# Gated cross-attention with a routed feed-forward on one core: three moves in the order of the attention's steps

## The chip, the cores and the metric

The kernel runs on one core of a Trainium2 chip. The metric is the device time of one execution in microseconds (us). A program on the chip drives TensorE (matrix multiply), VectorE, ScalarE, GpSimd and SyncE (here the queue that issues most transfers). Each takes its instructions in the order in which they are written, and they meet through semaphores alone. In the profile's rows they are PE (PEld: its weight loads), DVE, ACT, POOL and SP.

## The reference, cut to what matters

Eight batches of 512 latent rows with 256 features attend to 1024 context rows of the same batch, in 16 heads of 64. A feed-forward part follows in which each row goes to 8 of 64 experts.

```python
lat, ctx = layer_norm(_layernorm(x)), layer_norm(ctx_1024)
q, (k, v) = lat @ Wq, split(ctx @ Wkv)            # 16 heads of 64
k = concat([k1 * cos - k2 * sin, k2 * cos + k1 * sin])
attn = softmax(clip(q @ k.T * 64 ** -0.5, -11, 11))
x = x + tanh(g_xattn) * ((attn @ v) @ Wo + bo)

xf = _layernorm(x)
scores = sigmoid(xf @ router_w.T)                 # best 4 of 8 groups, then best 8 experts
routed = sum over experts e of c[:, e] * (relu(xf @ up_w[e]) ** 2 @ down_w[e])
shared = relu(xf @ shared_up_w) ** 2 @ shared_down_w
x = x + tanh(g_ffn) * (routed + shared)
```

## The kernel before, in words

There are four stages one behind the other: a setup, the attention, the end of the routing with the shared expert, and the experts. The change lies in the attention (`attention`, from L707), which takes most of the span.

**Pair steps.** Two heads make a pair, so a batch has eight pairs and the program 64. `loop` runs a pair step for each, two batches written out and six in a hardware loop (L807 to L810), and two more steps to drain. In the text "pair 3" is the step with p = 3 of a batch. A step works on three pairs at once: it projects the keys, queries and values of pair g, computes scores, exponentials and weighted values of pair g − 1 ("attend"), and divides and puts out pair g − 2 ("tail"). Each engine's `step` runs through eight positions c = 0 to 7, and within a position its instructions stand in the order of the code. Score tiles, of 128 context rows by 2 heads by 512 latents, are computed two at a time at even positions. To keep precision, the operands of the projections and scores are split in a high part and a remainder, and each product is three matmuls.

**One tile's way.** TensorE writes scores (L895), ScalarE takes the exponential (L1073), GpSimd clips it in place (L1162), VectorE adds the tile to the running sum `e_sum` (L1301, one tile behind the position: tile 1 with tile 0 at position 2, tile 2 at position 3, ..., tile 6 at position 7, tile 7 at position 0 of the next step), and TensorE multiplies tiles with the values (L947). At position 1 TensorE sums the 128 rows of `e_sum` into the denominator (L1012). That matmul waits for the last sum and for both result additions of the step before, as it writes the bank that they read.

**Keys and queries.** At positions 0 and 4 TensorE projects half of the keys into the bank `ps_k` (L908). ScalarE swaps their halves (L1056), VectorE multiplies by cosine and sine at positions 1 and 5 (L1311, L1312), GpSimd adds the two at positions 2 and 6 (L1158). At position 2 TensorE projects the queries into the same bank (L918), ScalarE copies them as their high part behind two exponentials (L1076), and VectorE subtracts the copy from the bank: the queries' remainder (L1317), at position 3 behind the addition of tile 2. The second key projection overwrites the bank and waits for it (L903).

**Output.** VectorE refines the reciprocal of the denominator at position 3 (L1320, L1322), GpSimd scales the raw output with it at positions 4 and 5 (L1166, L1168). TensorE multiplies the first half by `Wo` at position 6 (L1002) and the second at position 0 of the next step (L979), each into the bank `ps_y`, and VectorE adds the result to the rows (`add_result`, L1237): the first half at position 7 behind the addition of tile 6, the second at position 1. L979 waits for the first result addition (L977).

**Routing of the batch before.** `Router` spreads its work over the steps of the next batch. VectorE normalises the rows (L312, pair 2), TensorE turns them in two halves at position 4 of pairs 2 and 3 (L320), computes the logits at position 4 of pair 4 (L340) and the ranks at position 4 of pair 6 (L444 to L450). ScalarE copies the turned rows (L326), takes the tanh between two loads of its function tables (L346 and L1090) and copies the ranks (L456), all at position 5. These TensorE results lie in `ps_y`, between the reciprocal and the output of position 6, so TensorE waits for the reciprocal before them and for ScalarE's copy after them (L982 to L995). VectorE's choice of experts and slots follows at many positions, and part of it in the batch after that. GpSimd also scatters rows of an earlier batch (L1146) and computes the norms' reciprocals (L102). In pair 7 TensorE and ScalarE turn and split the rows and the context of the next batch in six chunks through the values' bank `ps_v` (L877, L1038), and VectorE takes the remainders (L1190). The values are projected into `ps_v` (L933) at positions 4, 6, 7 of pairs 0 and 4, at 0, 2, 4, 6 of pairs 1 and 5, and at 0 of pairs 2 and 6.

```python
                if project and c == 3:
                    dve.wait_ge(s_qe, g + 1)
                    dve.tensor_tensor(q_t[:, jj, 1], ps_k[:], f32(q_t[:, jj, 0]), ALU.subtract).then_inc(s_qlo, 1)
```

Of the kernel before, what the change touches and what calls it, by code (L numbers as in the profile page):

```python
# [706 lines left out]
def attention(nc, pers, rope, ins, wqk_dram, wv_dram, xs_dram, slots_dram, gates_dram, router):  # L707


    with ExitStack() as ctx:  # L710
# [162 lines left out]
        def _(pe):  # L873
# [77 lines left out]
            def step(g, m, c, project, attend, b=None, p=None):  # L951
                jj = m % 2
                att = 1 - jj
                tail = exists(g - 2)
# [27 lines left out]
                if routed(b) and c == 4 and p in (2, 3, 4, 6):  # L982
                    pe.wait_ge(s_rec, g + 1)
                    if p in (2, 3):
                        router.turn(pe, b - 1, p - 2, y_flat)
                    elif p == 4:
                        router.logits(pe, b - 1, y_flat)
                    else:
                        router.rank(pe, b - 1, y_flat)
                if routed(b) and c == 6 and p in (2, 3):  # L990
                    pe.wait_ge(router.copied, (b - 1) * 2 + p - 1)
                if routed(b) and c == 6 and p == 4:
                    pe.wait_ge(router.tanh_done, b)
                if routed(b) and c == 6 and p == 6:
                    pe.wait_ge(router.ranks_kept, b)  # L995

                if c == 6 and tail:
                    pe.wait_ge(s_on, 2 + g * 2 + 1)
                    pe.wait_ge(s_rec, g + 1)
                    pe.wait_ge(wo_loaded[jj], (g - jj) // 2 * 16 + 16)  # L1000
                    for i in range(2):
                        mm = pe.matmul(ps_y[:, i, :], o_n[:, i * P:(i + 1) * P], wo[:, jj], start=True, stop=True)  # L1002
                    mm.then_inc(s_out, 1)

# [25 lines left out]
        def _(act):  # L1030
# [29 lines left out]
            def step(g, m, c, project, attend, b=None, p=None):  # L1060
# [25 lines left out]
                if routed(b) and c == 5 and p in (2, 3):  # L1086
                    router.copy(act, b - 1, p - 2, y_flat)
                if routed(b) and c == 5 and p == 4:
                    router.tanh(act, b - 1, y_flat)
                    act.preload_act_table_set("natural_log_exp_and_others")  # L1090
                if routed(b) and c == 5 and p == 6:
                    router.keep_ranks(act, b - 1, y_flat)
# [91 lines left out]
        def _(dve):  # L1184
# [101 lines left out]
            def step(g, m, c, project, attend, b=None, p=None):  # L1286
                jj = m % 2
                tail = exists(g - 2)
                if c == 1 and exists(g - 3):
                    add_result(g - 1, 1)  # L1290
                if c == 0 and attend:
# [21 lines left out]
                if c == 7 and tail:  # L1313
                    add_result(g, 0)
                if project and c == 3:
# [647 lines left out]
```

## Time and profile before

| | us |
|---|---|
| median of 3 runs | 2515.09 (2514.86 to 2515.58) |
| the profiled execution | 2519.88 |
| its span, first to last instruction | 2518.0 |
| TensorE busy, matmuls | 2174.7 (86%) |
| VectorE busy | 2055.3 (82%) |
| GpSimd busy | 1706.1 (68%) |
| ScalarE busy | 1528.5 (61%) |

The table is of one profiled execution, and busy time is the union of an engine's instructions. A share of the span is a mean over stages with different limits. In rows of the timeline the first number is the start in us from the span's start, the second the duration; idle time of the engine ahead of the instruction, and who ended it, stand in brackets, and neighbouring instructions of one line are merged (x).

### The profile page before, as it was taken

The page shows a single profiled execution, that of the slowest core. Times are in us where ns is not written, and L with a number is a line of the kernel's source. Part 1 is how long each engine was busy: PE and PEld are TensorE (multiplying, and loading weights), DVE is VectorE, ACT ScalarE, POOL GpSimd, SP SyncE. Part 2 cuts the span into 40 slices and gives each one's busy share as a digit, 9 for nine tenths or more (in the row PEclk, how much of TensorE's full clock was granted, in tenths as well). Part 3 has the DMA queues.
Part 4 walks back from the last instruction along what each step waited for, and adds up shares of the span by engine and source line. Part 5 has one row for each costly group of instructions (what it writes and reads, how often), then busy time and mean ns, then how long its engine had stood idle before and what let it go on. Part 6 is the DMA issues. An engine that isn't in the chain of part 4 may idle for free. (4 is left out here: it accounts for less than half of the span.)

```text
span 2518.0 us, 40803 instructions
## 1 busy us (share of the span) xinstructions
PE 2174.7 (86%) x11366; PEld 1322.4 (53%) x11366; DVE 2055.3 (82%) x3507; ACT 1528.5 (61%) x2620; POOL 1706.1 (68%) x1515
## 2 busy tenths in 40 slices
PE   3999999889888988898889889888986989999890
PEld 2554545445444544454445445444543669978770
DVE  4788789978978898899889988988896857788884
ACT  4667666766665666566566656665662337766660
POOL 2776776587758776876787587868774700277776
PEclk9999999999999999999999999999997999999995
DMA  9633433111111111111112111111114447799994
GB/s 341 205 111 133 156 128 132 45 61 43 59 48 63 42 58 58 67 60 50 59 45 70 51 63 43 59 50 61 42 57 145 169 143 260 260 314 326 323 323 132
DMA packets 163061, 305.84 MB, mean 121 GB/s; under 512 B 19762, under 2 KB 99058, under 8 KB 160114
## 3 DMA queue, kind: packets, MB, share of 16 engines
q1 hardware_dynamic: 134706, 235.40, 27.6%
q0 software_dynamic: 24576, 67.14, 8.1%
q8 instruction: 110, 1.80, 0.3%
q14 instruction: 149, 1.22, 0.2%
q10 hardware_dynamic: 3520, 0.27, 0.1%
HBM read 172.99 MB, written 129.76 MB: 120 GB/s over the span
## 5 line engine op out<-in xcount | busy, mean ns | idle before, releaser
L1162 POOL TENSOR_SCALAR e<-e 128x1024 f32<-128x1024 f32 x512 | 633.9, 1238 | 253.7 <-ACT e L1073 199.1
L1301 DVE TENSOR_TENSOR e_sum<-e_sum,e 128x1024 f32<-128x1024 f32 x384 | 590.4, 1538 | 145.0 <-POOL e L1162 144.9
L1073 ACT ACTIVATE e<-scores 128x1024 f32<-128x1024 f32 x512 | 496.8, 1023 | 223.5 <-PE scores L895 211.0
L947 PE MATMUL ps_o<-e,v 128*64 128x512 f32 x2048 | 518.0, 628 | 11.4 <-ACT v L1100 10.6
L895 PE MATMUL scores<-q_t,k_t 64*128 64x512 f32 x3072 | 426.6, 410 | 8.5 <-issue 8.5
L1909 POOL DMA_INDIRECT more<-results_in_blocks,index x256 | 247.1, 965 | 249.5 <-DMA results_in_blocks<-more 166.5
L895 PEld LDWEIGHTS scores<-q_t,k_t 64*128 64x128 f32 x3072 | 271.2, 185 | 259.1 <-issue 212.5
L1056 ACT ACTIVATE k_sw<-ps_k 32x512 f32<-32x512 f32 x512 | 301.0, 588 | 91.2 <-PE ps_k L908 85.4
L1146 POOL DMA_INDIRECT rows_in_blocks<-room,r_index_now x192 | 291.0, 1516 | 44.8 <-issue 43.7
L1158 POOL TENSOR_TENSOR k_c<-k_c,k_sw 128x512 f32<-128x512 f32 x128 | 199.7, 1560 | 131.5 <-DVE k_sw L1312 129.5
L947 PEld LDWEIGHTS ps_o<-e,v 128*64 128x64 f32 x2048 | 128.6, 140 | 250.6 <-issue 227.7
L908 PE MATMUL ps_k<-ctx_t,wqk 128*128 128x512 f32 x768 | 214.5, 415 | 45.3 <-DVE q_t L1317 43.8
L933 PE MATMUL ps_v<-wv,ctx_t 128*128 128x512 f32 x768 | 211.3, 410 | 1.4 <-ACT v L1100 1.4
L908 PEld LDWEIGHTS ps_k<-ctx_t,wqk 128*128 128x128 f32 x768 | 136.0, 190 | 113.7 <-DVE q_t L1317 63.9
L1826 PE MATMUL ps_out<-down_all,room 128*128 (+1 forms) x640 | 193.7, 385 | 0.4 <-DVE room L1884 0.2
L933 PEld LDWEIGHTS ps_v<-wv,ctx_t 128*128 128x128 f32 x768 | 142.6, 188 | 43.4 <-ACT v L1100 7.9
L1851 DVE SCALAR_TENSOR_TENSOR x<-more,gate,x 128x256 f32<-128x256 f32 x256 | 123.1, 481 | 44.3 <-DMA more<-results_in_blocks,index 43.3
L1806 PE MATMUL ps_hid<-x_nat,room 128*128 128x128 f32 x1024 | 157.3, 276 | 0.0
L1100 ACT ACTIVATE v<-ps_v 128x512 f32<-128x512 f32 x128 | 76.5, 598 | 128.6 <-PE ps_v L933 128.6
L1783 ACT ACTIVATE x_nat<-ps_x 128x256 f32<-128x256 f32 x320 | 121.0, 379 | 54.4 <-PE ps_x L1833 51.1
L1833 PE MATMUL ps_x<-ident,x_nat 128*128 128x128 f32 x640 | 124.8, 277 | 29.9 <-DMA x_nat<-rows_in_blocks 27.6
L1806 PEld LDWEIGHTS ps_hid<-x_nat,room 128*128 128x128 f32 x1024 | 135.3, 193 | 0.4 <-issue 0.2
(291 smaller groups left out, 3558.1 us busy)
## 6 DMA issues: line engine op xcount, KB each, us to landing
rows_in_blocks<-room SPq DMA_DIRECT2D x16, 2560.0 KB, 10.7
x_nat<-rows_in_blocks SPq DMA_DIRECT2D x160, 256.0 KB
results_in_blocks<-more SPq DMA_DIRECT2D x80, 512.0 KB
wqk<-wqk_pairs SPq DMA_DIRECT2D x65, 512.0 KB, 3.5
wv<-wv_quads SPq DMA_DIRECT2D x17, 1024.0 KB, 5.3
x_nat<-in_ctx SPq DMA_DIRECT2D x9, 1024.0 KB, 7.0
wo<-in_L_xattn_Wo SPq DMA_DIRECT2D x66, 128.0 KB, 3.2
down_all<-in_L_ffn_down_w SPq DMA_DIRECT2D x16, 512.0 KB, 6.2
```

The costliest lines, as they stand in the source:

```text
L895: mm = pe.matmul(scores[:, c % 2, hh * N:(hh + 1) * N], k_t[rows, att, kp, c * P:(c + 1) * P], q_t[rows, att, qp, :], start=(part == 0), s ...
L908: mm = pe.matmul(ps_k[:], wqk[:, jj, bb, cc, 1], ctx_t[:, a, cc, half * N:(half + 1) * N], start=(k == 0), stop=(k == 5))
L933: mm = pe.matmul(ps_v[:], ctx_t[:, a, cc, tile * P:(tile + 1) * P], wv[:, bb, cc], start=(k == 0), stop=(k == 5))
L947: mm = pe.matmul(ps_o[hh * DH:(hh + 1) * DH, :], v[:, tile, buf, hh * DH:(hh + 1) * DH], e[:, tile % 4, hh * N:(hh + 1) * N], start=(tile ...
L1056: st = act.activation(k_sw[to], ps_k[of], ACT.Copy)
L1073: act.activation(e[:, tile % 4], scores[:, tile % 2], ACT.Exp, scale=SCALE).then_inc(s_exp, 1)
L1146: pool.indirect_dma_start(xs_dram, bass.IndirectOffsetOnAxis(ap=router.index_now[:, t, k:k + 1], axis=0), router.rows[:, t], None).then_in ...
L1158: pool.tensor_tensor(k_c[:], k_c[:], k_sw[:], ALU.add).then_inc(s_turned, 1)
L1162: pool.tensor_scalar(e[:, c % 4], e[:, c % 4], EXP_HI, EXP_LO, ALU.min, ALU.max).then_inc(s_clip, 1)
L1301: dve.tensor_tensor(e_sum[:], e[:, 0] if c == 2 else e_sum[:], e[:, tile % 4], ALU.add).then_inc(s_sum, 1)
L1806: mm = pe.matmul(ps_h[:, i % 2, 0:P], up[:, i, part] if i < E_R else now_up[:, i % 4, part], x_t[:, i % 4, part], start=(c == 0), stop=(c ...
L1909: pool.indirect_dma_start(land[:, k], None, y_dram[0:blocks_of(b, k) * P, :], bass.IndirectOffsetOnAxis(ap=at, axis=0)).then_inc(y_in[k], 16)
```

## The change

On VectorE the queries' remainder goes from position 3 to position 2, directly behind the addition of tiles 0 and 1; the first result addition (`add_result(g, 0)`) goes to the head of position 7, ahead of the addition of tile 6. On TensorE and ScalarE the routing's steps go into the bank `ps_v`, at moments when no values and no chunks are in it: the first half is turned at position 6 of pair 2, the second at position 2 of pair 3, the logits at position 6 of pair 3, the ranks at position 4 of pair 6, with ScalarE's copies, tanh and table loads one position later each. The waits for the reciprocal go; waits for the values' last copy and for ScalarE's reading ahead of the next use of `ps_v` come in.

```diff
@@ TensorE
-                if routed(b) and c == 4 and p in (2, 3, 4, 6):
-                    pe.wait_ge(s_rec, g + 1)
-                    if p in (2, 3):
-                        router.turn(pe, b - 1, p - 2, y_flat)
-                    elif p == 4:
-                        router.logits(pe, b - 1, y_flat)
-                    else:
-                        router.rank(pe, b - 1, y_flat)
-                if routed(b) and c == 6 and p in (2, 3):
-                    pe.wait_ge(router.copied, (b - 1) * 2 + p - 1)
-                if routed(b) and c == 6 and p == 4:
-                    pe.wait_ge(router.tanh_done, b)
-                if routed(b) and c == 6 and p == 6:
-                    pe.wait_ge(router.ranks_kept, b)
-
                 if c == 6 and tail:
...
+                if routed(b) and (p, c) == (2, 6):
+                    pe.wait_ge(s_v, 1 + (g // 4 + 1) * 8)
+                    router.turn(pe, b - 1, 0, ps_v[:])
+                if routed(b) and (p, c) == (3, 2):
+                    pe.wait_ge(router.copied, (b - 1) * 2 + 1)
+                    router.turn(pe, b - 1, 1, ps_v[:])
+                if routed(b) and (p, c) == (3, 6):
+                    router.logits(pe, b - 1, ps_v[:])
+                if routed(b) and (p, c) == (4, 4):
+                    pe.wait_ge(router.tanh_done, b)
+                if routed(b) and (p, c) == (6, 4):
+                    pe.wait_ge(s_v, 1 + (g // 4 + 1) * 8)
+                    router.rank(pe, b - 1, ps_v[:])
+                if routed(b) and (p, c) == (7, 2):
+                    pe.wait_ge(router.ranks_kept, b)
@@ ScalarE
-                if routed(b) and c == 5 and p in (2, 3):
-                    router.copy(act, b - 1, p - 2, y_flat)
-                if routed(b) and c == 5 and p == 4:
-                    router.tanh(act, b - 1, y_flat)
+                if routed(b) and (p, c) == (2, 7):
+                    router.copy(act, b - 1, 0, ps_v[:])
+                if routed(b) and (p, c) == (3, 3):
+                    router.copy(act, b - 1, 1, ps_v[:])
+                if routed(b) and (p, c) == (3, 7):
+                    router.tanh(act, b - 1, ps_v[:])
                     act.preload_act_table_set("natural_log_exp_and_others")
-                if routed(b) and c == 5 and p == 6:
-                    router.keep_ranks(act, b - 1, y_flat)
+                if routed(b) and (p, c) == (6, 5):
+                    router.keep_ranks(act, b - 1, ps_v[:])
@@ VectorE
+                if c == 7 and tail:
+                    add_result(g, 0)
                 if c == 0 and attend:
...
-                if c == 7 and tail:
-                    add_result(g, 0)
-                if project and c == 3:
+                if project and c == 2:
                     dve.wait_ge(s_qe, g + 1)
```

## Rows read from the trace of the kernel before

**Rows 1.** Sixth batch, pairs 0 to 7: length, then busy PE PEld DVE ACT POOL, PEclk

```profile
1182.56:1212.70 30.14, 27.39 (x135) 15.37 (x135) 27.46 (x53) 19.57 (x28) 16.93 (x13) 1.00 0.20 66
1212.70:1243.04 30.34, 27.52 (x134) 15.46 (x135) 23.44 (x30) 18.26 (x26) 25.61 (x27) 1.00 0.12 35
1243.04:1271.96 28.92, 24.20 (x114) 11.84 (x115) 26.23 (x39) 16.60 (x24) 26.65 (x24) 0.94 0.25 92
1271.96:1299.12 27.16, 23.80 (x114) 11.49 (x115) 22.50 (x26) 16.00 (x24) 22.95 (x20) 0.95 0.15 49
1299.12:1329.73 30.61, 29.48 (x152) 17.31 (x152) 22.84 (x30) 20.89 (x29) 23.59 (x22) 0.99 0.13 44
1329.73:1359.67 29.94, 27.26 (x136) 15.45 (x134) 28.86 (x47) 18.43 (x27) 22.29 (x19) 1.00 0.09 28
1359.67:1385.76 26.09, 24.18 (x129) 12.96 (x125) 25.00 (x32) 16.49 (x24) 21.62 (x18) 1.00 0.29 105
1385.76:1417.99 32.23, 24.84 (x135) 13.53 (x135) 29.12 (x34) 24.09 (x35) 19.17 (x15) 1.00 0.12 35
```

**Rows 2.** TensorE's waits, whole span: us in total, times, longest

```profile
PE ps_y L979 <- DVE x L1237: 48.0, 37, 5.6
PE ps_k L908 <- DVE q_t L1317: 43.8, 48, 1.5
```

**Rows 3.** VectorE's groups by line, the sixth batch: busy us, mean ns

```profile
L1237 DVE SCALAR_TENSOR_TENSOR x<-ps_y,minus_gate,x 128x512 f32 x16 | 11.9, 743 | 0.0
...
L1317 DVE TENSOR_TENSOR q_t<-ps_k,q_t 128x512 fp32r<-128x512 f32 x8 | 5.4, 680 | 0.0
```

**Rows 4.** VectorE's timeline, its waits in pairs 0 to 7

```profile
1203.71 2.07 DVE L1301 TENSOR_TENSOR e_sum<-e_sum,e 128x1024 f32<-128x1024 f32 x1 [1.85 <-POOL e L1162]
...
1220.23 2.08 DVE L1301 TENSOR_TENSOR e_sum<-e_sum,e 128x1024 f32<-128x1024 f32 x1 [5.19 <-POOL e L1162]
...
1234.41 2.07 DVE L1301 TENSOR_TENSOR e_sum<-e_sum,e 128x1024 f32<-128x1024 f32 x1 [1.09 <-POOL e L1162]
...
1277.74 2.08 DVE L1301 TENSOR_TENSOR e_sum<-e_sum,e 128x1024 f32<-128x1024 f32 x1 [3.36 <-POOL e L1162]
...
1314.87 0.69 DVE L1311 TENSOR_TENSOR k_c<-ps_k,cos_t 128x512 f32<-128x512 f32 x1 [2.07 <-ACT k_sw L1056]
...
1330.00 0.69 DVE L1311 TENSOR_TENSOR k_c<-ps_k,cos_t 128x512 f32<-128x512 f32 x1 [2.08 <-ACT k_sw L1056]
...
1364.87 2.07 DVE L1301 TENSOR_TENSOR e_sum<-e_sum,e 128x1024 f32<-128x1024 f32 x1 [1.02 <-POOL e L1162]
...
1416.50 0.69 DVE L1190 TENSOR_TENSOR ctx_t<-affine,ctx_t 128x512 fp32r<-128x512 f32 x1 [2.81 <-ACT ctx_t L1041]
```

**Rows 5.** Timeline of pair 0, positions 2 and 3

```profile
1185.43 1.23 DVE L1301 TENSOR_TENSOR e_sum<-e 128x1024 f32<-128x1024 f32 x1
...
1186.86 0.60 ACT L1076 ACTIVATE q_t<-ps_k 128x512 fp32r<-128x512 f32 x1 [0.27 <-PE ps_k L918]
```

**Rows 6.** TensorE's timeline, pair 2 at position 4 and pair 7

```profile
1255.24 1.08 PE L320 MATMUL ps_y<-ident,rows_now 128*128 128x128 f32 x4 [2.15 <-DVE rows_now L312]
1256.26 3.15 PE L947 MATMUL ps_o<-e,v 128*64 128x512 f32 x8
...
1396.02 1.65 PE L908 MATMUL ps_k<-ctx_t,wqk 128*128 128x512 f32 x6 [1.52 <-DVE q_t L1317]
...
1400.33 1.94 PE L947 MATMUL ps_o<-e,v 128*64 128x512 f32 x8
```

**Rows 7.** ScalarE's timeline, pair 3 at its end, pair 4 at position 5

```profile
1291.52 1.92 ACT L1073 ACTIVATE e<-scores 128x1024 f32<-128x1024 f32 x2
...
1314.76 1.28 ACT L346 ACT_TABLE_LOAD   x1
1316.06 0.38 ACT L346 ACTIVATE r_prob<-ps_y 128x256 f32<-128x256 f32 x1
```

**Rows 8.** GpSimd's timeline, pair 3 at its end

```profile
1295.04 1.21 POOL L1162 TENSOR_SCALAR e<-e 128x1024 f32<-128x1024 f32 x1
```

## The prediction, made before the changed kernel ran

> **What bounds the kernel now.** The page's busy shares come first: TensorE 86%, VectorE 82% of the span, so no engine is full and the order of work decides. The pair steps of a batch then show that the limit moves from step to step [rows 1]: I cut the sixth batch at the start of each step's denominator matmul (L1012). TensorE and VectorE are busy 20 to 29 us of each 26 to 32 us step, GpSimd 26.65 of 28.92 in pair 2. The table of waits names TensorE's two large stalls that the diff aims at: for the queries' remainder (L1317), 43.8 us in 48 waits, which is eight pairs in each of six batches, so batches 2 to 7 repeat one pattern, and batches 0 and 1 hardly have this wait; and for the first half's result addition (L1237) in front of the second output half (L979), 48.0 us [rows 2].
>
> These stalls are no sum to subtract. The denominator of a step waits for the *second* result addition, and VectorE reaches that only after all its earlier work. So I follow VectorE through the batch. Its work is the same before and after (the diff reorders, nothing is added), so a batch gets shorter by what VectorE's idle time gets shorter. The eight steps sum to 235.43 us with 205.44 us busy, which leaves 30.0 us idle [rows 1]. The timeline shows where most of it is and who ended it [rows 4]: waits for a clipped tile from GpSimd ahead of the second addition at position 3 (5.19 in pair 1, 3.36 in pair 3, pair 4 alike, 1.02 in pair 6), ahead of the last addition at position 7 (1.85 in pair 0, 1.09 in pair 1, pair 3 alike), for the swapped key halves (2.07 in pair 4, 2.08 at pair 5's head), and for ScalarE's context chunk in pair 7 (2.81).
>
> **The change part by part.** Durations are means of this batch: the remainder 0.68 us (0.680), a result addition 0.74 (0.743) [rows 3].
>
> *Remainder at position 2.* It may start when ScalarE has copied the queries: 1186.86 + 0.60 = 1187.46, 4.9 us after the step's start at 1182.56 [rows 5]. Where VectorE waits at position 3 longer than that, the 0.68 moves into the wait. Pair 1: the second addition starts 1220.23 − 1212.70 = 7.5 after the start, so the remainder (4.9 to 5.6) is hidden: −0.68. Pair 3 (5.8 after, 1277.74 − 1271.96) the same, and I take pairs 2 and 4 as like it. Pair 6: the addition started at 1364.87, 5.2 after the start; the remainder ends at 5.55, so 0.35 is added: −0.68 + 0.35 = −0.3. Pair 0 is the one that pays: its first addition ends at 1185.43 + 1.23 = 1186.66, and the position then went straight to slot work; now it waits 0.80 for the query copy [rows 5], with placing and crossing queued behind it, then the second addition, the reciprocal and the keys' multiplication: +0.80. Pairs 5 and 7 have routing work ahead of position 2, reach it after the query copy, and neither wait nor gain on VectorE.
>
> On TensorE the second key projection then starts without its wait. In pair 7 that is 1.52 us [rows 6], and it heads a chain (projection, key swap, chunk copies on ScalarE, transposes, scores) whose end is the 2.81 us wait of VectorE at 1416.50 [rows 4]; so pair 7 gets −1.5, and 1.3 of that wait stays as the cover.
>
> *First result addition ahead of the last sum.* Its input leaves TensorE at position 6, long before. Where VectorE waits at position 7 the 0.74 falls into the wait: pairs 0, 1 and 3, −0.74 each (1.85, 1.09, 1.09 wide enough) [rows 4]. Elsewhere VectorE has no gap there, the last sum comes 0.74 later, the second result addition and the denominator come when they came: nothing. There TensorE's stall at the second output half goes, and the denominator's wait is longer by as much.
>
> *Routing in the values' bank.* The transposes, logits and ranks no longer wait for the reciprocal (L1322) or hold the output bank; I cost their own matmuls as moved, not removed. The tanh with its two table loads (1.28 + 0.38 + 1.28 = 2.94 on ScalarE [rows 7]) goes from pair 4, position 5, to pair 3, position 7. In pair 4 the key swap no longer stands behind a values' projection that the logits had put off on TensorE, nor the exponentials behind the tables: the 2.07 wait goes. In pair 3 the tables stand ahead of the next step's first exponentials, which start at 1291.52 [rows 7]; they would start near 1294.5 and the first (half of 1.92) end near 1295.5, where GpSimd's clip starts at 1295.04 [rows 8]. So GpSimd's line is late by 0.5; with the key swap behind it I take 0.7, between 0 and the whole 2.94.
>
> *GpSimd carries part of this.* It is nearly full in pair 2 [rows 1], so from pair 1's reciprocal to pair 3 its line moves only by what the reciprocal moved (−0.68 + 0.1), and pair 2's 3rd-position wait grows by what its start gained more than that.
>
> Sum for a batch, as change of each step:
> pair 0: +0.80 − 0.74 = +0.1
> pair 1: −0.68 − 0.74 = −1.4
> pair 2: +0.7 (later clip, seen from its start) − 0.68 = 0.0
> pair 3: +0.7 − 0.68 − 0.74 = −0.7
> pair 4: +0.7 (clip) + 0.7 (tables) − 0.68 − 2.07 = −1.35
> pair 5: of the 2.08 at its head I take −1.7, since TensorE's line in pair 4 (29.48 busy in 30.61, the leaving logits among it) sets the rest
> pair 6: −0.3
> pair 7: −1.5
> Together −6.85, six batches −41.1.
>
> Batches 0 and 1 have no such wait to give; per pair between 0 and +0.80 (the pair-0 price), 0 to +12.8 for 16. I take +0.1 each, +1.6, since VectorE has idle time there too.
>
> TensorE's clock: in pair 2 the engine waited 2.15 and then ran slow, the eight value matmuls in 3.15 against 1.94 at full clock after a wait of 2.07 in pair 7 [rows 6]; a ratio of 1.62, near that of the levels 2.4 and 1.2 GHz with the change inside. That wait goes, but with VectorE full from pair 2's second addition on I estimate 2.3 us of waiting ahead of pair 3's denominator. At the slow level the 4.3 us from there to the query copy's start become 7.0, the remainder ends at 8.3 instead of 5.6, and the second addition (due at 6.4) is up to 1.9 late. I take a quarter, 0.5 a batch: +3.0.
>
> Total −41.1 + 1.6 + 3.0 = −36.5. The profiled execution took 2519.88 (span 2518.0, 1.9 around it), 4.8 above the median of 2515.09; the difference is taken off both: 2483.4 profiled, **2478.6** for the median. I say 2479.
>
> **The rivals.**
> *GpSimd gives it back.* For: 26.65 of 28.92 busy in pair 2; most of VectorE's waits end with its clips. Against: in pair 3 and pair 7 it is busy 22.95 and 19.17 [rows 1]. Then only what does not pass it stays, pairs 5 and 7: −3.2 × 6 = −19, 2496. Chance 0.15.
> *Tables hold the exponentials.* The whole 2.94 instead of 0.7 reaches the clips, +2.25 in seven batches, +16: 2495. Against: the clip's queue was 2.5 us behind the exponential's end. Chance 0.10. The Trainium skill (ScalarE: Activation LUTs, What ACT_TABLE_LOAD costs) adds a drain of about 1380 ns to each load of 1283 ns; that would add some 2.8 us per batch, an estimate by that page, 2498. The trace agrees on the load (1.28) and not on the drain: the tanh starts 0.02 us after the load ends [rows 7], so I give it no more than this rival's chance.
> *Port of GpSimd and VectorE.* An addition beside a clip takes 2.08, alone 1.23 [rows 4, 5]. In the light batches the second addition started with its tile's clip and now starts 0.7 later, under the next clip: +0.85 × 16 = +13.6 in place of 1.6, 2491. Chance 0.05. The Trainium skill (SBUF — State Buffer, Who interferes with whom) says that whichever of two such operations starts first holds the shared pair and the other waits it out; by that rule this is the case, while remainder and result additions, with one input in PSUM, stay at their length.
> *Slower: the remainder ties VectorE to a slow TensorE.* Place: position 2 of pairs 0 to 4 and 6. If TensorE waits ahead of the denominators in all of these as it waited in pair 2, and runs slow after it, the query copy comes 2.7 later, the remainder ends at 8.3, and the second addition, due at 7.5 in pair 1, 5.8 in pair 3 (2 and 4 taken alike) and 5.2 in pair 6, loses 0.8, three times 2.5, and 3.1, pair 0 loses 2.7: 14.1 − 6.85 = +7.25 a batch, 43 in six, 2558. With half of it, 7 a batch, it is even; that is the point. For: VectorE's order is what makes TensorE wait. Against: the clock is 0.99 or 1.00 in six of eight steps [rows 1]. Chance 0.07.
> *Nothing.* TensorE's waits move to the denominators and VectorE's gaps refill elsewhere: 2515. Against: named waits with hidden work. Chance 0.06.
>
> **How the numbers follow.** Forecast 0.57, so faster 0.57 + 0.15 + 0.10 + 0.05 = 0.87, same 0.06, slower 0.07 (0.2%, about 5 us, is what a measurement can tell). The range 2455 to 2503 holds the forecast and the first three rivals; its lower end is light batches at 0, no slow clock, and 3 us a batch more from shorter waits in pairs 2 and 4.
>
> **What would show it.** Right: no wait of L908 for the remainder; pair 7 near 30.7 and pairs 4 and 5 each over 1 us shorter; pair 0 within 0.5 of 30.14; a VectorE wait of about 0.8 at pair 0's position 2; the wait at the second output half gone in pairs 1 and 3. Wrong: a granted clock that falls in pair 3, pair 4 longer through late exponentials, GpSimd waits at position 3 that have grown by all that the rest gained.

## The result, and the profile after

The changed kernel takes 2477.97 us (median of 4 runs, 2474.0 to 2478.32) against 2515.34 us beside it (4 runs, 2514.86 to 2518.32): ratio 0.9845, 95% interval 0.9828 to 0.9862. The forecast was 2479. The total was met; the steps by which it was reached were met only in part, and below is what paid instead. The profiled execution took 2474.0 with a span of 2472.3, so between the two profiled executions the span fell by 45.7, more than the 37.4 between the medians: the one profile lies 4.0 below its median, the other 4.5 above. All sums below are of the profiled spans.

The busy line of the page (busy time, share of the span and instructions of each engine):

```profile
PE 2164.6 (88%) x11366; PEld 1329.2 (54%) x11366; DVE 2039.6 (83%) x3507; ACT 1527.6 (62%) x2620; POOL 1696.0 (69%) x1515
```

The first thing to see is VectorE (DVE). It runs 3507 instructions, and they took 15.7 us less than in the table of before (2055.3). The prediction held this work constant and derived the gain from idle time alone.

The sixth batch again, cut at the denominators (L1013 now), one row for each pair step: start and end, length, then busy PE PEld DVE ACT POOL, granted clock (1.00 is TensorE's level of 2.4 GHz throughout, the other level is 1.2), DMA share, GB/s. It answers [rows 1].

```profile
1163.01:1192.38 29.37, 27.34 (x134) 15.40 (x135) 26.50 (x53) 19.48 (x28) 17.29 (x13) 1.00 0.19 66
1192.38:1221.53 29.15, 27.20 (x135) 15.52 (x135) 24.09 (x30) 18.32 (x26) 24.68 (x26) 1.00 0.15 51
1221.53:1251.16 29.63, 24.03 (x115) 11.98 (x115) 26.59 (x39) 16.41 (x23) 26.99 (x27) 0.94 0.21 76
1251.16:1277.42 26.26, 23.75 (x131) 13.39 (x131) 21.95 (x25) 17.64 (x25) 21.45 (x18) 1.00 0.14 46
1277.42:1306.78 29.36, 27.33 (x135) 15.37 (x135) 25.09 (x31) 20.02 (x30) 26.15 (x24) 1.00 0.16 54
1306.78:1336.05 29.27, 28.58 (x134) 16.37 (x136) 26.06 (x47) 17.84 (x25) 20.13 (x17) 0.94 0.09 27
1336.05:1360.65 24.60, 23.80 (x129) 13.03 (x125) 21.79 (x32) 16.85 (x24) 21.26 (x18) 1.00 0.30 110
1360.65:1391.41 30.76, 24.56 (x134) 13.46 (x135) 29.18 (x34) 23.73 (x34) 21.69 (x16) 1.00 0.12 38
```

The batch went from 235.43 to 228.40. VectorE's busy time in it went from 205.44 to 201.24, its idle time from 29.99 to 27.16: of 7.0 us, 4.2 came from VectorE's own operations, which ran shorter, and 2.8 from idle time. In pair 0 all of it is work: busy −0.96, length −0.77. Most of the 4.2 are the 56 additions to `e_sum`: 86.9 us before and 82.3 after, 24 of them longer than 1.6 us before and 19 after. What makes one long shows in the last addition of pair 6, before with the clip that starts ahead of it, and after with the clip that starts behind it:

```profile
1382.69 1.20 POOL L1162 TENSOR_SCALAR e<-e 128x1024 f32<-128x1024 f32 x1
1382.91 2.05 DVE L1301 TENSOR_TENSOR e_sum<-e_sum,e 128x1024 f32<-128x1024 f32 x1
```

```profile
1358.64 1.21 DVE L1306 TENSOR_TENSOR e_sum<-e_sum,e 128x1024 f32<-128x1024 f32 x1
1359.07 1.68 POOL L1165 TENSOR_SCALAR e<-e 128x1024 f32<-128x1024 f32 x1
```

Of the two the later one lasted longer. This is an account of VectorE's time and not of the gain. With the result addition alone (the first set of experiments below) VectorE worked 5.35 us less in this batch, and the batch got 2.1 shorter; with the remainder alone it worked 2.3 more, and the batch got 1.6 shorter.

The waits (engine, tile and line waited with, releaser: us in total, times, longest):

```profile
DVE q_t L1320 <- ACT q_t L1077: 98.0, 55, 4.0
PE ps_y L1013 <- DVE x L1240: 80.1, 50, 3.3
DVE e_sum L1306 <- POOL e L1165: 64.1, 55, 2.0
PE ps_y L979 <- DVE x L1240: 21.9, 12, 3.2
```

Of the two stalls in [rows 2], the one for the queries' remainder (43.8) is gone and the one at the second output half fell from 48.0 to 21.9; VectorE's waits for clipped tiles ahead of its sums fell from 144.9 to 64.1. Two others grew: TensorE waits 80.1 ahead of the denominators (37.5 before), and VectorE 98.0 for the query copy ahead of the remainder (3.1 before). Of these five kinds 151 us went and 138 came, while the kernel got 46 us shorter: waits do not add up to time.

Where the 45.7 came from, batch by batch (denominator of pair 0 to the next one, batch 0 from the span's start): batch 0 **+7.7**, batch 1 −4.0, batches 2 to 7 −8.4, −8.5, −6.4, −7.0, −7.5, −6.3, the rest behind them −5.3. The six batches give 44.1 (41.1 less 3.0 for the clock was forecast), batches 0 and 1 cost 3.7 (1.6), and the rest was forecast at nothing. In the last item no gain is shown: the changed kernel and the ones built on it below took 626.0 to 633.3 us for it, the kernel before 631.4.

### The profile page after: what moved, and what is told of

It is laid out like the page before. It is cut to its first block and busy times, and to the rows that moved or that the text cites. A ratio compares the mean times of both kernels' runs of the same rounds, so it can differ in the third digit from the quotient of the medians.

```text
span 2472.3 us, 40793 instructions
## 1 busy us (share of the span) xinstructions
PE 2164.6 (88%) x11366; PEld 1329.2 (54%) x11366; DVE 2039.6 (83%) x3507; ACT 1527.6 (62%) x2620; POOL 1696.0 (69%) x1515
## 3 DMA queue, kind: packets, MB, share of 16 engines
q1 hardware_dynamic: 134706, 235.40, 27.8%
## 5 line engine op out<-in xcount | busy, mean ns | idle before, releaser
L1165 POOL TENSOR_SCALAR e<-e 128x1024 f32<-128x1024 f32 x512 | 644.5, 1259 | 236.0 <-ACT e L1074 184.6
L1306 DVE TENSOR_TENSOR e_sum<-e_sum,e 128x1024 f32<-128x1024 f32 x384 | 580.0, 1511 | 64.3 <-POOL e L1165 64.1
L947 PE MATMUL ps_o<-e,v 128*64 128x512 f32 x2048 | 507.8, 618 | 25.7 <-POOL e L1165 15.1
L895 PE MATMUL scores<-q_t,k_t 64*128 64x512 f32 x3072 | 436.7, 417 | 8.2 <-issue 8.2
L895 PEld LDWEIGHTS scores<-q_t,k_t 64*128 64x128 f32 x3072 | 277.5, 190 | 260.6 <-issue 212.1
L1057 ACT ACTIVATE k_sw<-ps_k 32x512 f32<-32x512 f32 x512 | 301.1, 588 | 38.5 <-PE ps_k L908 32.2
L1149 POOL DMA_INDIRECT rows_in_blocks<-room,r_index_now x192 | 266.3, 1387 | 44.8 <-issue 40.6
L1161 POOL TENSOR_TENSOR k_c<-k_c,k_sw 128x512 f32<-128x512 f32 x128 | 192.7, 1505 | 126.0 <-DVE k_sw L1317 124.6
L1084 ACT ACTIVATE k_t<-k_c 128x512 fp32r<-128x512 f32 x128 | 80.2, 627 | 152.3 <-POOL k_c L1161 152.3
L1013 PE MATMUL ps_y<-e_sum,ones_dh 128*64 128x512 f32 x256 | 72.4, 644 | 80.1 <-DVE x L1240 80.1
```

Of the source, the lines that this page charges most:

```text
L895: mm = pe.matmul(scores[:, c % 2, hh * N:(hh + 1) * N], k_t[rows, att, kp, c * P:(c + 1) * P], q_t[rows, att, qp, :], start=(part == 0), s ...
L947: mm = pe.matmul(ps_o[hh * DH:(hh + 1) * DH, :], v[:, tile, buf, hh * DH:(hh + 1) * DH], e[:, tile % 4, hh * N:(hh + 1) * N], start=(tile ...
L1057: st = act.activation(k_sw[to], ps_k[of], ACT.Copy)
L1149: pool.indirect_dma_start(xs_dram, bass.IndirectOffsetOnAxis(ap=router.index_now[:, t, k:k + 1], axis=0), router.rows[:, t], None).then_in ...
L1165: pool.tensor_scalar(e[:, c % 4], e[:, c % 4], EXP_HI, EXP_LO, ALU.min, ALU.max).then_inc(s_clip, 1)
L1306: dve.tensor_tensor(e_sum[:], e[:, 0] if c == 2 else e_sum[:], e[:, tile % 4], ALU.add).then_inc(s_sum, 1)
```

## The experiments

**Each part alone.** Three kernels: the kernel before with one of the three edits each.

```
remainder alone:   -if project and c == 3:   (L1315 of before)
                   +if project and c == 2:
addition alone:    "if c == 7 and tail: add_result(g, 0)" moved from behind the
                   sums and the cos/sin products to behind add_result(g - 1, 1)
routing alone:     the changed kernel with both of these undone
```

> The kernel before with the queries' remainder alone moved to position 2. Theory (waits and clock): pair 0 pays about 0.8 us a batch for the query copy, pairs 1 to 4 give 0.7 each of which pair 2 keeps nothing, pair 6 0.3, pair 7 1.5, so 3 us in each of six batches, 2497 us; batch 0 stays within 2 us, as TensorE still waits at the second output half and so not for longer ahead of the denominator. Rival (shared port): what counts is which VectorE operation runs beside a clip; pair 0 then gains about 1 us in spite of its wait, and batch 0 loses as much as in the changed kernel, 7 us.

> The kernel before with the first result addition alone moved ahead of the last sum. Theory: 0.74 us in pairs 0, 1 and 3 of six batches, of which GpSimd's line takes back one, 1.5 us a batch, 2506 us; the wait at the second output half shrinks and the wait ahead of the denominator grows. Rival (the two waits are one): TensorE's waits only change places, 2515 us.

> The kernel before with the routing alone moved to the values' bank. Theory: pairs 4 and 5 lose the waits for the swapped key halves (2.07 and 2.08), less 0.7 for the tables ahead of pair 4's exponentials, 3 us in seven batches, 2494 us. Rival (logits and tables are only moved): what pair 4 gains pair 3 loses, 2512 us.

Measured: remainder alone 0.9980 (0.9971 to 0.9990), addition alone 1.0004 (0.9989 to 1.0018), routing alone 0.9969 (0.9956 to 0.9982). Together that is −0.47%; the whole change is −1.55%. None of the three theories held: the ratios stand for 2510, 2516 and 2507 us, where 2497, 2506 and 2494 were expected. By pair, in the sixth batch of each profile, as change against before (us):

| pair | predicted | remainder | addition | routing | their sum | whole change |
|---|---|---|---|---|---|---|
| 0 | +0.1 | −0.12 | −0.65 | −0.02 | −0.79 | −0.77 |
| 1 | −1.4 | −0.30 | −0.92 | −0.03 | −1.25 | −1.19 |
| 2 | 0.0 | −0.24 | +1.05 | +0.17 | +0.98 | +0.71 |
| 3 | −0.7 | +0.09 | −1.49 | +0.68 | −0.72 | −0.90 |
| 4 | −1.35 | −0.30 | +1.60 | −2.45 | −1.15 | −1.25 |
| 5 | −1.7 | +0.01 | −1.66 | +0.06 | −1.59 | −0.67 |
| 6 | −0.3 | −0.51 | −0.60 | +0.01 | −1.10 | −1.49 |
| 7 | −1.5 | −0.19 | +0.59 | +1.81 | **+2.21** | **−1.47** |

In this batch pairs 0 to 6 nearly add up: −5.62 from the parts, −5.56 in the whole. What the parts seem to lack sits in pair 7, 3.7 us. Over batches 2 to 7 the parts lack 36 us (−8.1 against −44.1): 19 in pair 7, from nothing to 8.6 in a batch, and 17 in the other pairs. Some 10 of these 17 go with two pairs that run slow in three batches of a part: pair 1 with the remainder alone (granted clock 0.95, 31.7 us instead of 30.0) and pair 6 with the addition alone (0.94, 27.0 instead of 25.5). The rest is not explained.

TensorE's timeline of pair 7 with the remainder alone (start, duration, engine, line, tiles, form, count, then in brackets the idle time ahead and who ended it):

```profile
1392.32 1.12 PE L877 MATMUL ps_v<-ident,x_nat 128*128 128x128 f32 x4 [2.06 <-ACT affine L1038]
1393.37 3.03 PE L947 MATMUL ps_o<-e,v 128*64 128x512 f32 x8
```

The second key projection ended 1.8 us earlier than before, as intended, but after the wait of 2.06 for the chunk the transposes took 1.12 instead of 0.66 and the value matmuls 3.03 instead of 1.94, and ate it. The same eight matmuls behind the same wait in pair 7 of batches 2 to 7: before slow in two of six, remainder alone slow in six (3.02 to 3.27), routing alone slow in six (3.09 to 3.62), addition alone in four, the whole change in two. That is what an experiment must tell from an early projection that is worth nothing.

**Pair 7's wait filled.**

```
 (remainder alone, and ahead of pair 7's chunk transposes at position 5, batches 1 to 7)
+pe.wait_ge(s_part, g + 1)
+for _ in range(7): pe.transpose(y_flat[:, 0:P], pers.ident[:], pers.ident[:])
```

> The kernel before with the remainder moved alone, and seven dummy 128x128 transposes (TensorE, into the output bank once the reciprocal's first half has read it) in pair 7's position 5, where TensorE waits 2.07 us for a context chunk. In the remainder-alone run this stall was followed by a slow TensorE in all six loop batches (the next eight value matmuls in 3.0 to 3.3 us, 1.94 at full clock), and pair 7 lasted 32.0 although its second key projection started 1.77 earlier. Clock theory: with the dummies the value matmuls take 1.94, pair 7 comes to about 30.3, six times 1.6 is about 10 us: 2502 us (ratio 0.9945). Rival, the early projection is worth nothing because the chain behind it is held by something else: pair 7 stays at 32.0, 2512 us. Rival, the dummies are in the way: 2514.

The edit holds for batch 1 too, which the expectation leaves out.

Measured: 0.9942 (0.9922 to 0.9962), where the remainder alone gave 0.9980. TensorE's timeline of the same place:

```profile
1388.61 0.98 PE L962 MATMUL ps_y<-ident 128*128 128x128 f32 x7 [0.74 <-DVE o_n L1324]
1389.93 0.66 PE L877 MATMUL ps_v<-ident,x_nat 128*128 128x128 f32 x4 [0.35 <-ACT affine L1042]
1390.52 1.94 PE L947 MATMUL ps_o<-e,v 128*64 128x512 f32 x8
```

Useless matmuls made the kernel faster: the value matmuls took 1.94 in all six batches. The clock theory stands, its size does not: pair 7 came to 31.16, not 30.3, because the next denominator then waited 2.08 for VectorE, and in three of six batches pair 0 behind it ran slow and lost 1.2 again: in the sixth it takes 31.18 at a granted clock of 0.95, and 30.02 at 1.00 in the run without the filler.

**Two parts at a time.**

```
addition + routing:   the changed kernel with the remainder back at c == 3
remainder + routing:  the changed kernel with add_result(g, 0) back behind the sums
```

> The changed kernel with the remainder back at position 3 (result addition ahead and routing in the values' bank stay). If the parts add up pair by pair except for TensorE's clock in pair 7: pairs 0 to 6 per loop batch -0.65, -0.97, +1.2, -0.85, -0.8, -1.6, -0.6 = -4.3 against before, pair 7 (no early projection) +0.6 at full clock, about +2.3 when TensorE runs slow behind the chunk wait; batch 0 +5.6, batch 1 -1: 2507 if pair 7 is slow in every batch, 2497 if it is at full clock in every one (before: slow in 2 of 6). Rival, the remainder and the other two parts work on one another through VectorE's order, so that two parts give as little as one: 2511.

> The changed kernel with the result addition back behind the last sum (remainder ahead and routing in the values' bank stay). Parts adding up pair by pair except for the clock in pair 7: pairs 0 to 6 -0.1, -0.3, -0.1, +0.75, -2.7, 0.0, -0.5 = -3.0; pair 7 (earlier projection) 30.3 at full clock (-1.9), 32.1 slow (-0.1); batches 0 and 1 -1.5 together: 2485 at full clock in every batch, 2495 at slow in every one. Rival, the three work on one another through VectorE's order and two give as little as one: 2505 (sum of the ratios of the two alone 0.9949: 2502).

Measured: addition and routing 0.9929 (0.9907 to 0.9950), in the span expected from adding up; remainder and routing 0.9951 (0.9933 to 0.9968), outside it, on the rival's value, by a mechanism that is only half the rival's. Its pair 7 came to 30.61 in the sixth batch (30.3 expected at full clock) and pair 4 to 28.32 (27.9 by adding up). What it lost is mostly in pair 5, 32.79 instead of 29.9 (30.0 to 32.8 over the six batches), at a granted clock of 0.90:

```profile
1339.73 1.10 PE L979 MATMUL ps_y<-wo,o_n 128*128 128x256 f32 x4 [2.08 <-DVE x L1240]
1340.48 2.81 PE L933 MATMUL ps_v<-wv,ctx_t 128*128 128x512 f32 x6
1343.98 3.68 PE L947 MATMUL ps_o<-e,v 128*64 128x512 f32 x8 [0.69 <-ACT v L1103]
```

The wait for VectorE at the second output half is 2.08 here, 1.42 before, and that much is the rival's; behind it the values' projection takes 2.81 instead of 1.74 and the value matmuls 3.68 instead of 1.94. The addition ahead of the last sum removes this wait, and with it the slow stretch. The wait by itself does not make the stretch: with the remainder alone it is 2.05 at the same place, and these matmuls stay at full clock in all six batches, while here they run slow in five. So the parts do work on one another, and in both places found most of it is through which waits leave TensorE slow. What decides which ones do stays open.

**What the addition does in pair 5.** The prediction gave it nothing there. TensorE, ScalarE and VectorE of pair 5's end, before:

```profile
1354.73 1.10 PE L979 MATMUL ps_y<-wo,o_n 128*128 128x256 f32 x4 [1.42 <-DVE x L1237]
1355.48 1.74 PE L933 MATMUL ps_v<-wv,ctx_t 128*128 128x512 f32 x6
...
1357.26 0.60 ACT L1100 ACTIVATE v<-ps_v 128x512 f32<-128x512 f32 x1 [2.73 <-PE ps_v L933]
1357.88 1.19 ACT L1056 ACTIVATE k_sw<-ps_k 32x512 f32<-32x512 f32 x2
...
1359.19 0.69 DVE L1311 TENSOR_TENSOR k_c<-ps_k,cos_t 128x512 f32<-128x512 f32 x1 [0.34 <-ACT k_sw L1056]
```

and with the addition alone (denominator at 1333.70 instead of 1329.73):

```profile
1357.11 1.02 PE L979 MATMUL ps_y<-wo,o_n 128*128 128x256 f32 x4
1357.78 1.74 PE L933 MATMUL ps_v<-wv,ctx_t 128*128 128x512 f32 x6
...
1359.56 0.60 ACT L1100 ACTIVATE v<-ps_v 128x512 f32<-128x512 f32 x1 [1.07 <-PE ps_v L933]
1360.18 1.19 ACT L1056 ACTIVATE k_sw<-ps_k 32x512 f32<-32x512 f32 x2
...
1361.50 0.69 DVE L1313 TENSOR_TENSOR k_c<-ps_k,cos_t 128x512 f32<-128x512 f32 x1 [0.17 <-ACT k_sw L1056]
```

Read it as a chain: the output half waits on TensorE, behind it in TensorE's order stands a values' projection, behind its copy on ScalarE stands the key swap, and that is what VectorE multiplies next. From the denominator, the copy starts at 27.5 before and 25.9 with the addition, VectorE's multiplication at 29.5 and 27.8. The stall of 1.42 was on the path, and pair 5 got 1.66 shorter.

**Batch 0.**

```
remainder back:  if project and c == (3 if batch 0 else 2):
addition back:   in batch 0 add_result(g, 0) stands behind the sums, as before
```

> The changed kernel with the queries' remainder at position 3 in batch 0 alone. Theory (clock): batch 0 lost 7.7 us in the profile because TensorE waits up to 3.3 us ahead of the denominators there, then runs slow, and VectorE stands at the remainder until the late query copy; with the remainder behind the addition the batch gets these 7 us back, 2471 us. Rival (the loss is from the result addition or from additions beside clips): under 2 us come back, 2476 us or more.

> The changed kernel with the result addition back behind the last sum in batch 0 alone. Theory (the result addition ahead lets TensorE end its values early, it then waits 3.3 instead of 1.3 us ahead of the denominators of pairs 3 and 4 and runs slow behind them): batch 0, now 260.1, comes to about 254 (252 before), the whole to 2472 (ratio 0.9825). Rival (the loss belongs to the addition and the remainder together; giving the remainder back brought 1.5): batch 0 stays at 258 or more, 2476.

Measured: with the remainder back batch 0 takes 258.6 instead of 260.1, and the whole 0.9840 (0.9817 to 0.9863), not to be told from the changed kernel; that theory fell. With the addition back batch 0 takes 253.76, and the whole 0.9824 (0.9807 to 0.9841). This interval overlaps the changed kernel's, but the batch itself is clear: the four profiles with the addition and the remainder ahead in it have 260.1 to 261.9, the two with the addition back 253.8 and 254.0. So the loss is the addition's, as its run alone also says (258.0). The batch in the changed kernel and then with the addition back:

```profile
0.00:260.12 260.12, 201.48 (x956) 113.10 (x956) 179.73 (x244) 158.00 (x237) 145.24 (x146) 0.98 0.56 191
```

```profile
0.00:253.76 253.76, 197.02 (x956) 111.20 (x956) 178.81 (x244) 157.89 (x237) 152.09 (x146) 1.00 0.57 196
```

Of the 6.4 us, 4.5 are TensorE's busy time for the same 956 instructions. Pair 3's denominator shows how; first the changed kernel:

```profile
123.14 1.97 PE L1013 MATMUL ps_y<-e_sum,ones_dh 128*64 128x512 f32 x4 [3.33 <-DVE x L1240]
125.04 2.23 PE L895 MATMUL scores<-q_t,k_t 64*128 64x512 f32 x12
```

and with the addition back:

```profile
118.79 1.10 PE L979 MATMUL ps_y<-wo,o_n 128*128 128x256 f32 x4 [1.32 <-DVE x L1240]
...
123.04 1.08 PE L1013 MATMUL ps_y<-e_sum,ones_dh 128*64 128x512 f32 x4 [1.28 <-DVE x L1240]
124.05 1.66 PE L895 MATMUL scores<-q_t,k_t 64*128 64x512 f32 x12
```

Two waits of 1.3 us, with 3 us of matmuls between them, became one of 3.33, and the denominator and the scores behind it take 4.2 us instead of 2.7. With the remainder back there is the same long wait (3.29), and the two groups take 1.08 and 1.66. Pair 3 lasts 24.77 then, 26.43 in the changed kernel and 24.21 with the addition back, so most of its loss goes with the slow matmuls. That they cause all of the batch's loss isn't shown: pair 2 lost 0.9 with no wait ahead of its denominator.

**Pair 0, and what VectorE's wait of 0.8 costs.**

```
 (changed kernel, pair 0 only)
-remainder ahead of the routing work of position 2
+remainder behind it
```

> The changed kernel with pair 0's remainder put behind the routing work of position 2 (placing, crossing) instead of ahead of it. The prediction's account (VectorE's work is constant, so a wait of 0.80 is lost time): pair 0 gets 0.8 shorter, 28.6 instead of 29.37, seven batches 5.6 us, ratio 0.982. Rival (the two placing operations L487 and L490 ran beside GpSimd's clip, 1.06 and 0.98 long, and run 0.67 and 0.22 behind the wait; so the wait costs nothing and giving it back brings the long form back): pair 0 unchanged within 0.2, ratio 0.9845.

Measured: pair 0 29.56 (29.37 in the changed kernel), the whole 0.9851 (0.9833 to 0.9870). The wait costs nothing. VectorE's timeline before, where the first placing operations run under GpSimd's clips:

```profile
1185.87 2.80 POOL L1162 TENSOR_SCALAR e<-e 128x1024 f32<-128x1024 f32 x2 [0.83 <-ACT e L1073]
...
1186.57 1.06 DVE L487 SCALAR_TENSOR_TENSOR room<-r_opened,room 128x64 f32 x1
1187.77 0.97 DVE L490 TENSOR_TENSOR room<-room,r_opened 128x64 f32 x1
```

and with the remainder alone, where the predicted wait is there (0.83; 0.82 in the changed kernel) and the placing comes as the clips end (1181.62 + 2.80 = 1184.42 there):

```profile
1183.24 0.69 DVE L1317 TENSOR_TENSOR q_t<-ps_k,q_t 128x512 fp32r<-128x512 f32 x1 [0.83 <-ACT q_t L1076]
1183.85 0.65 DVE L487 SCALAR_TENSOR_TENSOR room<-r_opened,room 128x64 f32 x1
1184.64 0.22 DVE L490 TENSOR_TENSOR room<-room,r_opened 128x64 f32 x1
```

With the remainder late again they are back at 1.06 and 0.97. A stretch of 0.8 us is lost either way, as a wait or as two operations that last 1.16 longer. The Trainium skill (SBUF — State Buffer, Who interferes with whom) has a VectorE operation with two SBUF inputs contend with a GpSimd instruction that reads SBUF; the two placing operations agree, while the remainder, with one input in PSUM, takes 0.69 in either place.

**Pair 5's denominator filled.** In the changed kernel pair 5 starts slow in four of six batches (29.2 to 29.3 us at 0.94; the other two take 27.7 at 1.00; the expectation below has five). First TensorE, ScalarE and VectorE there:

```profile
1306.78 1.49 PE L1013 MATMUL ps_y<-e_sum,ones_dh 128*64 128x512 f32 x4 [2.03 <-DVE x L1240]
1308.19 2.81 PE L895 MATMUL scores<-q_t,k_t 64*128 64x512 f32 x12
...
1313.26 0.69 DVE L1320 TENSOR_TENSOR q_t<-ps_k,q_t 128x512 fp32r<-128x512 f32 x1 [1.95 <-ACT q_t L1077]
```

```
 (changed kernel, ahead of pair 5's denominator, batches 1 to 7)
+pe.wait_ge(s_v, 1 + g // 4 * 8 + 4)
+for _ in range(10): pe.transpose(ps_v[:, 0:P], pers.ident[:], pers.ident[:])
```

> The changed kernel with ten dummy 128x128 transposes on TensorE (into the values' bank, once the values there are copied) ahead of pair 5's denominator, in batches 2 to 7, where the changed kernel waits 2.03 us and the denominator then takes 1.49 instead of 1.08 and the next scores 2.81 instead of 1.65. Clock theory: these go back to 1.08 and 1.65, the query copy ends 4.85 after the denominator's start instead of 6.45, VectorE's wait of 1.95 at the remainder shrinks to about 0.3, pair 5 (29.27 in five of six batches) comes to 28.3 as it is with the remainder back at position 3; about 5 us in all, ratio 0.9825. Rival, GpSimd's or VectorE's line sets pair 5 and the clock is a symptom: 29.3, 0.9845.

Measured: pair 5 went to 27.72, more than expected, and the kernel did not change: 0.9840 (0.9823 to 0.9856). Over the six batches pair 5 gave 6.1, pair 6 took back 1.9 (25.1 instead of 24.6), and pair 7, with slow value matmuls in six batches instead of two, took back 6.0. Pairs 5 and 7 in this run:

```profile
1306.74:1334.46 27.72, 27.03 (x135) 15.59 (x137) 27.14 (x47) 17.63 (x25) 21.01 (x17) 1.00 0.09 29
1359.55:1391.68 32.13, 26.23 (x134) 13.76 (x135) 28.34 (x34) 23.63 (x34) 21.07 (x16) 0.95 0.13 36
```

Pair 5 is at full clock, and pair 7, at 1.00 in the changed kernel, is at 0.95.

**The tables elsewhere.**

```
-if routed(b) and (p, c) == (3, 7):  router.tanh(...), table load
+if routed(b) and (p, c) == (4, 3):
```

> The changed kernel with the tanh and its two table loads (2.94 us of ScalarE) at pair 4, position 3 instead of pair 3, position 7, so that pair 3's last exponentials (23.28 to 25.20 after its start, 19.56 in the kernel before) and the key swap behind them (ends 27.60, before 23.89) are early again, and VectorE's wait of 1.60 for that swap at pair 4's head goes. The prediction's term for the tables was 0.7 a batch through GpSimd's clips: pairs 3 and 4 together 0.7 shorter in seven batches, 5 us, ratio 0.9825. Rival, the whole delay passes on: 2.5 a batch, ratio 0.978. Rival, VectorE's wait moves from the head to position 3, where GpSimd's clip follows the denominator: unchanged, 0.9845.

Measured: slower, 0.9892 (0.9872 to 0.9912), which none of the three expected. Pair 4 took 31.47 instead of 29.36, pair 5, at full clock here, 27.70 instead of 29.27. In the changed kernel ScalarE's end of pair 3 and VectorE's head of pair 4 are:

```profile
1271.24 1.28 ACT L346 ACT_TABLE_LOAD   x1
1272.53 0.38 ACT L346 ACTIVATE r_prob<-ps_v 128x256 f32<-128x256 f32 x1
...
1276.38 2.38 ACT L1057 ACTIVATE k_sw<-ps_k 32x512 f32<-32x512 f32 x4
...
1278.88 0.69 DVE L1316 TENSOR_TENSOR k_c<-ps_k,cos_t 128x512 f32<-128x512 f32 x1 [1.60 <-ACT k_sw L1057]
...
1284.66 2.08 DVE L1306 TENSOR_TENSOR e_sum<-e_sum,e 128x1024 f32<-128x1024 f32 x1 [1.63 <-POOL e L1165]
```

With the tables at pair 4, position 3, the 1.60 is gone and VectorE's time is not: it waits for a clip at position 2 (1.09), longer for the query copy (1.54, 1.03 before this edit) and for the clip at position 3, and again at position 6 (1.02), where the exponentials now come late. The wait at position 3:

```profile
1292.49 2.08 DVE L1306 TENSOR_TENSOR e_sum<-e_sum,e 128x1024 f32<-128x1024 f32 x1 [2.17 <-POOL e L1165]
```

From the denominator that second addition starts at 7.24 in the changed kernel and at 7.78 here: the wait moved and grew. The end of pair 3 is the better place of the two.

**All that helped, together.** The changed kernel with the addition behind the sums in batch 0 and both fillers.

> The changed kernel with the result addition behind the last sum in batch 0 and with both dummy fillers (ten transposes ahead of pair 5's denominator, seven in pair 7's wait for the chunk) in batches 2 to 7. If each does what it did alone: batch 0 at 253.8 (-6.4), pair 5 at 27.7 and pair 6 at 25.1 (-1.55 + 0.5 in six batches: -6), pair 7's value matmuls at 1.94 in every batch (slow in two of six of the changed kernel, in all of the run with pair 5's filler alone: -3 to -8): 2463 to 2465, ratio 0.979. Rival (with pair 5's filler alone pair 7 ran slow and gave the gain back, so the slow stretch goes to the next wait whatever is filled): the fillers are worth nothing, 2473, ratio 0.9825, and another stretch, pair 0 or pair 1, shows the slow matmuls.

Measured: 2471.79 us (2470.11 to 2473.39), ratio 0.9812 (0.9799 to 0.9826). Its interval lies just below the changed kernel's; over the run with batch 0 alone (0.9824, 0.9807 to 0.9841) no gain is shown. Batch 0 is 254.00, pair 5 27.71, pair 7 30.81, and its value matmuls are at full clock in all six batches. Yet against the profile with batch 0 alone, batches 2 to 7 are only 3.9 us shorter: pair 5 gives 4.6 and pair 7 4.0, and pairs 1, 4 and 6 take back 2.0, 1.6 and 1.6. The part behind the batches took 3.5 more. Pair 1 is slow (30.3 to 30.9 us at 0.94 instead of 29.15 at 1.00) in four of six batches, in three without the fillers and in one of the changed kernel. So the rival's number held, and each filler does its work where it stands. That a filled wait sends the slow stretch on to the next one is what pair 5's filler shows for pair 7; for pair 1 it isn't shown.

## Why the prediction came out, and where it did not

*The central account failed.* "Its work is the same before and after, so a batch gets shorter by what VectorE's idle time gets shorter": 2.8 of 7.0 us were idle time, and 4.2 were VectorE operations that ran shorter, most of them additions. Pair 0 is the clean case: the wait came as predicted (0.80, measured 0.82), its price of +0.80 did not (−0.12 with the remainder alone, and undoing it in the changed kernel saved nothing). Two of the signs named for being right did not come: pair 0 moved by 0.77 instead of staying within 0.5, and pair 5 gave 0.67 instead of over 1.

*Remainder.* Priced at −0.68 in pairs 1 to 4, it gave −0.30, −0.24, +0.09 and −0.30. In pair 4 the second addition starts 0.25 earlier from the denominator, because GpSimd's clip does, and the reciprocal behind it then ran 0.5 longer beside the next clip. Pair 6 is the one near its term (−0.3, measured −0.51).

*Addition.* −0.74 was near in pairs 0 and 1 (−0.65, −0.92); pair 3 gave −1.49 in this batch and −0.4 to −1.5 over the six. "Elsewhere nothing" was wrong in every pair: −1.66 in pair 5 (the chain above), +1.60 in pair 4, +1.05 in pair 2, −0.60 and +0.59 in pairs 6 and 7. The cause in pair 4 stays open; it is not the clock, as with the addition alone the pair takes 32.2 at 1.00 as well as at 0.95. In pair 2 the step starts earlier and GpSimd, busy 26.99 of 29.63 with the rows' issues and the norm's small operations, does not come earlier with it: the second addition starts 6.5 after the denominator before and 7.6 now, behind its clip. Of the rival that GpSimd gives all back, this is what came true, 0.71 of the 1.19 that pair 1 had gained.

*Routing.* The place was right, the pair wrong. −2.07 for the key swap's wait is found in pair 4 (−2.45 with routing alone), −1.7 at pair 5's head is not (+0.06); pair 5 owed its gain to the addition. The tables were taken as +0.7 in pair 4 by way of GpSimd's clips; routing alone gives +0.68 in pair 3 and a VectorE wait of 0.94 for the key swap (1.60 in the changed kernel). The tanh again starts 0.01 us after its table load ends, as in [rows 7].

*Pair 7.* −1.5 was predicted and −1.47 measured (−0.4 to −3.6 over the six batches), but not by the term as it stood: with the remainder alone the same 1.8 us earlier projection brought 0.19. It pays only where TensorE stays at full clock behind the chunk wait. The prediction priced the clock in pair 3 alone (+3.0 in all), and pair 3 rose from 0.95 to 1.00; the clock fell in pair 5 (0.94 in four batches) and, from batch to batch, in pair 7. In pair 2 the wait of 2.15 went as predicted, but one of 2.48 came at the second output half, and the clock is 0.94 as before. There it costs nothing: the pair takes 29.63 at 0.94 and 29.64 in the one batch at 1.00.

*Batch 0.* +0.1 a pair was taken, from the remainder's price; the cost is 6.4 us, and it is the addition's, through a longer wait ahead of the denominators and slow matmuls behind it. That mechanism stood in the text as the slower rival, tied to the remainder and to the loop batches; it came in another place, by another edit.

So the total was near in good part by luck: errors of both signs met. In pairs 2 to 5 the forecast was −3.75 a batch and the profile has −2.11; in pairs 0 and 6 it was −0.2 and the profile has −2.26. Outside the loop, batch 0's 7.7 met batch 1's −4.0 and the −5.3 behind the batches.

## What to carry to other kernels

Cut a loop into steps, and for each stall ask what stands behind the waiting instruction on every engine it releases: the 1.42 us ahead of pair 5's output half was worth 1.66 because a projection, a copy and a swap were queued behind it, and 44 us of TensorE's waits for the remainder were worth 0.2% by themselves. Edits to an order are to be judged together where a clock depends on the waits: three edits worth 0.5% in sum gave 1.55% as one. And an idle 0.8 us on VectorE beside a GpSimd operation may be no loss, since the work put there would have run slow.

## What the runs showed of the hardware

The same wait of 2.06 to 2.07 us left TensorE at full clock in some batches and slow in others (eight value matmuls 1.94, or 2.8 to 3.7 us over all runs), in one kernel and one execution, so such a row is a chance to be counted over batches, not a price. Filling a wait with seven to ten dummy transposes kept TensorE at full speed behind it in the three runs that had it; behind two of them another pair ran slow more often (pair 0 in three batches instead of none, pair 7 in six instead of two). A slow stretch costs only where something waits for it: pair 2 of the changed kernel lasts the same at 0.94 and at 1.00, pair 5 takes 29.2 or 27.7. The mean granted clock stayed between 0.963 and 0.971 in the profiled executions, whose spans went from 2518 to 2471 us.
